# Rearranged prologue, tail transforms moved, two loads moved in an attention and spectral kernel

## What was changed

Seven things are changed.

- The prologue loads the identity (128 x 128) first, then the input, then the weights, and the rest of the constants behind the weights. The fillers (`keep_busy`) ahead of the means read another tensor.
- The preparation pieces of the prologue up to the last query/key piece use seven banks (three score banks and the four of the ring) instead of three.
- The four value pairs of the prologue stand behind the first four row-max units instead of ahead of them.
- In the prologue the odd half of group 0's key stack is copied by three transfers that ScalarE issues.
- The filler at the start of the tail's last part is gone, and the turn back of the last group's output stands ahead of the four leftover inverse transforms.
- `load_x` goes from step 3 to step 26, `load_residual` from step 17 to step 30.
- The first max tiles and the first `turned` use fixed banks, and the waits for banks follow.

```diff
...
 PACK_AT = 7
-RESIDUAL_AT = 17
-LOAD_AT = 3
+RESIDUAL_AT = 30
+LOAD_AT = 26
 NORM_AT = 3
...
-        EARLY_BANKS, LATE_BANKS = SCORE_BANKS, 6
+        EARLY_BANKS, LATE_BANKS = SCORE_BANKS + RING, 6
+        N_EARLY = [kind for kind, _ in PREP].index("v")
         late_banks = (ring[:, 0, :], ring[:, 1, :], ring[:, 2, :],
...
         def early_bank(no):
-            return scores[:, no % EARLY_BANKS, :]
+            if no >= N_EARLY:
+                return scores[:, (no - N_EARLY) % SCORE_BANKS, :]
+            no %= EARLY_BANKS
+            return scores[:, no, :] if no < SCORE_BANKS else ring[:, no - SCORE_BANKS, :]
...
                     n, b = n + len(RING_ORDER), b - 1
-                if isinstance(b, int) and b < -1:
-                    return None
+                if isinstance(b, int) and b < 0:
+                    return b, RING_ORDER[n]
                 if in_body(b, RING_ORDER[n]):
...
-        def max_bank(g, unit, i):
-
+        def max_bank(b, g, unit, i):
+
+            if b == 0 and g == 0 and unit < AHEAD:
+                return ring[:, i, :]
             return ring_bank(("max", (STEPS * g + unit - AHEAD) % IN_BODY, i))
...
         def turned_in(b, u):
-            return ring_bank(("turned", u))[0:HMAX, 0:P]
+            return (scores[:, 2, :] if isinstance(b, int) and b < 0 else ring_bank(("turned", u)))[0:HMAX, 0:P]
...
         BUSY = (2, 2, 1, 2, 2)
-        BUSY_LATE = {"start": 1, ("turn", 2): 1, ("mean", 0): 1, ("var", 0): 2, ("spread", 0): 2,
+        BUSY_LATE = {"start": 0, ("turn", 2): 1, ("mean", 0): 1, ("var", 0): 2, ("spread", 0): 2,
                      ("dftw", 3): 3, ("dfth", 5): 2, ("mix2", 4): 6, ("lin", 7): 4}
...
-            def stack(b, g, part_of):
+            def stack(b, g, part_of, odds=(0, 1)):
...
                 after(sp, scores_made, TILES * (NG * (b - 1) + g + 1))
-                for n, odd in itertools.product(range(len(Q_PARTS)), range(2)):
+                for n, odd in itertools.product(range(len(Q_PARTS)), odds):
                     at = 64 * odd + n * HD
...
             def prologue():
+                at, n = where["ident"]
+                sp.dma_start(cst[:, at:at + n], consts[:, at:at + n]).then_inc(constants_loaded, 16)
                 sp.dma_start(x_in[:, :, :], image(x, 0)).then_inc(x_loaded, 16)
-                sp.dma_start(cst[:, :], consts).then_inc(constants_loaded, 16)
                 mixer_loads = [
...
                     sp.dma_start(wv[rows, :, :], w_rows[:, :, 2 * C:3 * C]).then_inc(weights_loaded, 16)
+                sp.dma_start(cst[:, n:n_const], consts[:, n:n_const]).then_inc(constants_loaded, 16)
                 load_x(1)
...
                     for part_of in ("q0", "k", "q1"):
-                        stack(0, g, part_of)
+                        stack(0, g, part_of, (0,) if (g, part_of) == (0, "k") else (0, 1))
                     if g == 1:
...
                     prep_piece(0, kind, k, early_bank(no))
+                    if (kind, k) == ("qk", 11):
+                        prep_taken(act, 0, "qk", 7)
+                        act.wait_ge(stack_ones, 1)
+                        for n in range(len(Q_PARTS)):
+                            at = 64 + n * HD
+                            act.dma_start(k_stack[at:at + HD, 0:2, :].bitcast(F32),
+                                          qk_parts[64 + 32:P, K_PARTS[n], 1, :].bitcast(F32)
+                                          ).then_inc(stacked[0], 16)
...
         def _(dve):
-            def take_max(slot, g, unit, i):
+            def take_max(slot, b, g, unit, i):
                 half, hp, qt, odd, which = max_unit(unit, i)
...
                 nc.vector.tensor_reduce(row_max[:, which, m:m + 1],
-                                        max_bank(g, unit, i),
+                                        max_bank(b, g, unit, i),
                                         AX.X, ALU.max).then_inc(max_taken, 1)
...
                     for i in range(4):
-                        take_max(0, 0, unit, i)
+                        take_max(0, 0, 0, unit, i)
                     if unit == HUNITS:
-                        split_shift(0, 0, 0, turned_in(0, IN_BODY - 3))
+                        split_shift(0, 0, 0, turned_in(-1, IN_BODY - 3))
...
                     for tile in tiles[:2]:
-                        take_max(tile[0], *tile[2:])
+                        take_max(*tile)
                     for piece, *job in jobs_of(b, u, MID, prep, post, prep_piece, post_piece):
...
                     for tile in tiles[2:]:
-                        take_max(tile[0], *tile[2:])
+                        take_max(*tile)
                     if u in shift_steps(prep):
...
                 of, (which, *what) = held
+                if isinstance(of, int) and of < 0:
+                    pe.wait_ge(max_taken, 4 * (AHEAD - 1) + RING_NO[entry] % RING + 1)
+                    return
                 if which == "max":
...
-                bank_free(body, ("max", u, i))
+                if body == -1:
+                    after(pe, max_taken, no + 1 - RING)
+                else:
+                    bank_free(body, ("max", u, i))
                 rows = slice(64 * odd, 64 * odd + KQ)
-                mm(max_bank(g, unit, i),
+                mm(max_bank(b, g, unit, i),
                    q_stack[rows, g, half, hp, P * qt:P * (qt + 1)],
...
                 pe.wait_ge(max_joined, halves(b, g, half) + 1)
-                bank_free(body, ("turned", u))
+                if body != -1:
+                    bank_free(body, ("turned", u))
+                else:
+                    prep_taken(pe, 0, "v", 7)
                 nc.tensor.transpose(turned_in(body, u), full_max[:, :],
...
                 pe.wait_ge(constants_loaded, 16)
-                for no, (kind, k) in enumerate(PREP):
+                for no, (kind, k) in enumerate(PREP[:N_EARLY]):
                     if no >= EARLY_BANKS:
                         prep_taken(pe, 0, *PREP[no - EARLY_BANKS])
+                    if kind == "mean":
+                        pe.wait_ge(constants_loaded, 32)
                     if (kind, k) == ("qk", 0):
...
                     if (kind, k) == ("turn", 2):
-                        keep_busy(BUSY[1])
+                        keep_busy(BUSY[1], inv_all)
                     if kind == "mean":
...
                 keep_busy(BUSY[4])
-                pe.wait_ge(cleared, 6)
-                pe.wait_ge(ones_set, 1)
+                for kind, k in PREP[N_EARLY - EARLY_BANKS:N_EARLY]:
+                    prep_taken(pe, 0, kind, k)
                 for unit in range(AHEAD):
...
                         max_tile(-1, u, 0, 0, 0, unit, i)
+                    if unit < 4:
+                        no = N_EARLY + 2 * unit + 1
+                        if unit > 0:
+                            for kind, k in PREP[no - 1 - SCORE_BANKS:no - SCORE_BANKS + 1]:
+                                if kind == "v":
+                                    prep_taken(pe, 0, kind, k)
+                        prep_pair(0, *PREP[no], (early_bank(no - 1), early_bank(no)))
                     if unit == HUNITS:
                         turn_shift(-1, u, 0, 0, 0)
+                pe.wait_ge(cleared, 6)
+                pe.wait_ge(ones_set, 1)
                 for kind, k in PREP[-EARLY_BANKS:]:
...
+            def turn_back():
+                pe.wait_ge(o_by_token, 4)
+                for t in range(NT // 2):
+                    for half in range(2):
+                        last = mm(scores[ROWS * half:ROWS * (half + 1), 2, P * t:P * (t + 1)],
+                                  o_tokens[:, t + NT // 2 * half, :, :].rearrange("p h d -> p (h d)"),
+                                  ident, start=True, stop=True)
+                last.then_inc(o_turned_back, 1)
+
             def tail():
...
                 for n, (kind, k) in enumerate(late):
+                    if (kind, k) == ("idftw", 0):
+                        turn_back()
                     if n >= RING:
...
                     post_taken(pe, b - 1, kind, k)
-                pe.wait_ge(o_by_token, 4)
-                for t in range(NT // 2):
-                    for half in range(2):
-                        last = mm(scores[ROWS * half:ROWS * (half + 1), 2, P * t:P * (t + 1)],
-                                  o_tokens[:, t + NT // 2 * half, :, :].rearrange("p h d -> p (h d)"),
-                                  ident, start=True, stop=True)
-                last.then_inc(o_turned_back, 1)
                 keep_busy(BUSY_LATE["start"])
```

## What the kernel has to compute

```python
def reference(x, w_qkv, w_o, w1, b1, w2, b2, bias_w, bias_b):   # argument names shortened
    x = x + _L0_conv_ref(_gn(x), w_qkv, w_o)
    x = x + _L1_conv_ref(_gn(x), w1, b1, w2, b2, bias_w, bias_b)
    return x

# _gn: group norm over 32 groups of 6 channels, all pixels of an image
# _L0_conv_ref: attention over the n = 1024 pixels, 12 heads of 16
    attn = jnp.einsum('bhqd,bhkd->bhqk', q, k) * scale
    attn = jax.nn.softmax(attn, axis=-1)
    out = jnp.einsum('bhqk,bhkd->bhqd', attn, v)
    ...
    out = out @ w_o
# _L1_conv_ref: spectral mixer in 4 blocks of 48 channels
    bias = x @ bias_w.T + bias_b
    xf = jnp.fft.rfftn(xb, axes=(1, 2), norm='ortho')
    ...
    out = jnp.fft.irfftn(xc, s=(H, W), axes=(1, 2), norm='ortho')
    return out + bias
```

## Where the time went without the edit

| what | value |
|---|---|
| median of three runs (lowest, highest) | 1496.27 us (1491.05, 1497.83) |
| the profiled execution: time, span | 1497.2 us, 1495.3 us |
| mean granted TensorE clock over the span | 0.977 |
| PE, DVE, ACT, POOL busy | 95%, 77%, 68%, 13% |
| first row-max matmul, first score matmul | 50.18 us, 81.22 us |
| the body's last output matmuls end | 1418.27 us |
| granted clock in 0 to 15 us, 20 to 30 us, 35 to 50 us, 55 to 80 us | 1.00, 0.50, 1.00, 0.50 |

### Its profile

One profiled execution on the slowest core, in us unless ns is written; L12 is line 12 of the kernel. 1 busy time (PEld: TensorE's weight loads), 2 busy tenths in 40 slices (PEclk: granted clock), 3 DMA queues, 4 the chain that ended last, 5 costly groups with the idle time before them and its releaser, 6 DMA issues.

```text
span 1495.3 us, 27421 instructions
## 1 busy us (share of the span) xinstructions
PE 1425.8 (95%) x9986; PEld 683.4 (46%) x9986; DVE 1158.1 (77%) x2155; ACT 1009.6 (68%) x2018; POOL 187.5 (13%) x277
## 2 busy tenths in 40 slices
PE   7699989899999999999999999999999999999988
PEld 4344333444545454444445454444545454434455
DVE  3687888788798878998798878998799978988041
ACT  1055777577776777677776777677777777677712
POOL 2000000130010300130010400121000400030000
PEclk7789999999999999999999999999999999999999
DMA  4430312313323414413322414413323324311213
GB/s 115 75 65 2 86 33 60 63 55 79 86 70 72 97 52 82 108 48 83 88 65 68 103 50 89 107 42 79 87 56 67 98 55 88 86 50 45 62 43 87
DMA packets 100463, 106.37 MB, mean 71 GB/s; under 512 B 24745, under 2 KB 77417, under 8 KB 100329
## 3 DMA queue, kind: packets, MB, share of 16 engines
q1 hardware_dynamic: 98616, 103.19, 30.1%
q10 hardware_dynamic: 1712, 1.43, 0.4%
HBM read 26.99 MB, written 6.67 MB: 23 GB/s over the span
## 4 chain that ended last, share of the span: by engine, by line
PE 79%; DVE 7%; DMA 6%; POOL 2%; issue 2%; SPq 2%; ACT 1%; ACTq 0%; DVEq 0%; POOLq 0%
PE o_acc L1288 21%; PE ring L1267 15%; PE scores L1235 14%; PE ring L1311 10%; DVE row_max L1033 5%; DMA inv_all<-inv_rows 4%; PE ring L1300 3%; PE ring L1424 2%; PE ring L1411 2%; PE ring L1417 2%; PE ring L1403 2%; PE scores L1311 1%; SPq L703 1%; POOL inv_all L577 1%; PE ring L1322 1%
## 5 line engine op out<-in xcount | busy, mean ns | idle before, releaser
L1033 DVE TENSOR_REDUCE row_max<-ring 128x1 f32<-128x512 f32 x1536 | 974.8, 682 | 181.6 <-PE ring L1267 175.2
L930 ACT ACTIVATE probs<-scores 128x512 f32<-128x512 f32 x1536 | 828.8, 600 | 271.1 <-PE scores L1235 270.2
L1267 PE MATMUL ring<-k_stack,q_stack 48*128 48x512 f32 x1536 | 589.1, 465 | 27.5 <-DVE row_max L1033 24.9
L1235 PE MATMUL scores<-q_stack,k_stack 50*128 50x512 f32 x1536 | 594.2, 460 | 2.6 <-DMA q_stack<-shift 1.3
L1288 PE MATMUL o_acc<-probs,v_aug 128*18 128x512 f32 x3072 | 407.5, 603 | 2.4 <-ACT probs L930 1.2
L1235 PEld LDWEIGHTS scores<-q_stack,k_stack 50*128 50x128 f32 x1536 | 244.0, 186 | 317.6 <-ACT probs L930 300.5
L1267 PEld LDWEIGHTS ring<-k_stack,q_stack 48*128 48x128 f32 x1536 | 246.1, 188 | 147.1 <-DVE row_max L1033 99.2
L577 POOL TENSOR_TENSOR inv_all<-o_raw,inv_all 128x1024 f32<-128x1024 f32 x23 | 54.5, 2371 | 585.8 <-DMA inv_all<-inv_rows 585.8
L1288 PEld LDWEIGHTS o_acc<-probs,v_aug 128*18 128x18 f32 x3072 | 51.9, 96 | 123.2 <-issue 87.8
L1311 PE MATMUL ring<-xt,w_qk 64*128 64x256 f32 x504 | 62.3, 379 | 0.0
L1311 PEld LDWEIGHTS ring<-xt,w_qk 64*128 64x128 f32 x504 | 48.8, 186 | 9.0 <-DVE row_max L1033 3.8
(11 more groups left out here) (158 smaller groups left out, 1097.8 us busy)
## 6 DMA issues: line engine op xcount, KB each, us to landing
q_stack<-qk_parts SPq DMA_DIRECT2D x288, 64.0 KB, 2.2
k_stack<-qk_parts SPq DMA_DIRECT2D x144, 128.0 KB, 4.2
inv_all<-inv_rows SPq DMA_DIRECT2D x23, 512.0 KB
rows_b<-rows_a SPq DMA_DIRECT2D x122, 96.0 KB, 2.8
x_in<-in_x_dram SPq DMA_DIRECT2D x8, 768.0 KB, 5.0
x_res<-in_x_dram SPq DMA_DIRECT2D x8, 768.0 KB, 4.7
spec_b<-spec_a SPq DMA_DIRECT2D x60, 102.0 KB, 2.3
o_t<-inv_all SPq DMA_DIRECT2D x184, 32.0 KB, 1.9
```

The source lines that it names most:

```text
L930: nc.scalar.activation(probs[:, GH * (s % 2) + h, :], scores[:, n % SCORE_BANKS, :], ACT.Exp, scale=SCALE).then_inc(probs_made, 1)
L1033: nc.vector.tensor_reduce(row_max[:, which, m:m + 1], max_bank(g, unit, i), AX.X, ALU.max).then_inc(max_taken, 1)
L1235: mm(scores[:, n % SCORE_BANKS, :], k_stack[rows, 2 * g + hp, P * kt:P * (kt + 1)], q_stack[rows, g, half, hp, :], start=True, stop=True). ...
L1267: mm(max_bank(g, unit, i), q_stack[rows, g, half, hp, P * qt:P * (qt + 1)], k_stack[rows, 2 * g + hp, HALF * which:HALF * (which + 1)], st ...
```

## Expected

TensorE was taken as nearly always busy in the body, with time won ahead of it, in its few waits and behind it. Prologue 9, tail 2, body 2.5: 13.5 us, so 1483 us from 1496.3 us, range 1476 to 1491 us.

## Measured

Change in run time: -1.4%.

| | before | after |
|---|---|---|
| median of four runs each | 1496.88 us (1491.05 to 1497.83) | 1474.86 us (1474.24 to 1477.2) |
| ratio of after to before, 95% interval | | 0.9855 (0.9824 to 0.9887) |
| the profiled execution: time, span | 1497.2 us, 1495.3 us | 1474.24 us, 1472.4 us |
| mean granted clock of that execution | 0.977 | 0.986 |
| first query/key matmul | 21.81 us | 20.45 us |

The kernel became 22.0 us faster by the medians, 22.9 us by the spans of the profiled executions. By the marks in the table 15.8 us of those were won ahead of the first score matmul, 4.4 us from there to the last copy of the attention output, and 2.7 us behind it.

A forecast was written before the change was run, and what follows sets the result against it.

The forecast's parts named there:

- The start of the query/key stage: Prologue: with the identity sent first, the first transposes start earlier, but the group means need the rest: 1 us gained.
- The query/key stage: Prologue: with seven banks the six query/key pairs run back to back, 13.5 us instead of 20.0 us: 6 us gained.
- From the pairs to the first row-max matmul: Prologue: value pairs and filler moved behind first row-max units uncover the key-stack wait, copies landing 5 us later: 3 us gained.
- The value pairs under the row maxima: Prologue: under the row maxima, which VectorE bounds, the four value pairs nearly hide; 1 us taken off the gain.
- The body: Body: projections wait 6.3 us for o_t, behind the input load; moving that load to turn 26 wins 2.5 us.
- The tail: Tail: the 1.09 us of turning back and the 1.05 us filler leave the chain: 2 us won.
- The strongest way to the other side: Prologue into body: half clock covers value pairs and 15 us further; body loses 8 us or more, time near 1499 us.

## Review

### Why the prediction had the direction right and the size too small

The forecast was 1483 us, 13.5 us faster than 1496.3 us; measured were 1474.86 us, 22.0 us faster and below the range, which ended at 1476 us. The main cause of the gain is the query/key stage of the prologue, six pairs of products of twelve matmuls each, which fell from 20.0 us to 8.0 us in the profiled executions. TensorE puts its results into banks and may use a bank again only when another engine has read it; with seven banks instead of three it goes from pair to pair without waiting for VectorE. Half clock below is a granted clock of 0.50, full clock 1.00. With three banks put back alone, the kernel took 1485.2 us, 9 us more by the ratios to the kernel before (0.9916 against 0.9855, intervals that just overlap); with seven banks alone in the kernel before, it took 1490.84 us against 1496.85 us and its stage 9.6 us instead of 20.0 us.

- **The start of the query/key stage, forecast 1 us earlier.** It came 1.4 us earlier, 20.45 us against 21.81 us, but the order of the loads is not all of it. Where the clock was full up to 16.4 us or longer, the stage began at 20.45 to 20.91 us with the new order (four kernels) and at 21.16 and 21.22 us with the old; where the half clock began sooner, at 15.7 and 16.05 us, it began at 21.60 us and 21.81 us. So the order is worth 0.2 to 0.8 us in like executions. With the old load order put back alone, the kernel took 1476.76 us, a difference that the runs cannot tell from none.
- **The query/key stage, forecast 6 us shorter. This is the term that was mis-sized.** It became 12.0 us shorter. The sum was 3 x 2.93 + 3 x 1.57 = 13.5 us, three pairs at half clock and three at full clock; against 20.0 us that is 6.5 us, entered as 6. Two things in it were wrong. First, back to back the pairs overlap and each takes 8.0 / 6 = 1.33 us at full clock; 1.57 us is a lone pair from its first start to its last end, and the next pair starts before that end. Second, the forecast kept the half clock of the kernel before for half of the stage: in the changed kernel's profiled execution the clock was 1.00 throughout, since its half clock had come and gone at 16.4 to 19.9 us, ahead of the stage. That was that execution's luck: in the five other kernels with seven banks the clock was low for the first 3 to 5 us, and the stage took 9.5 to 10.2 us. The clock is the smaller part: by estimate from these rows, at full clock throughout, three banks would take 6 x (1.57 + 1.09) = 16.0 us and seven take 8.0 us, so 8 us are the banks' and the 4 us up to 20.0 us are three pairs at 2.93 us instead of 1.57 us. What held the clock low for 17.1 us in the kernel before stays open.
- **From the pairs to the first row-max matmul, forecast 3 us won.** It was 0.2 us: 8.35 us before, 8.13 us after. This step failed too. The wait that the forecast named did appear, but it is longer: the last copy of the key stack was to land 5 us after the pairs ended, and it landed 7.9 us after. The 5 us held for the slow pairs of the kernel before, where it landed 4.7 us after their end. There the key copies were issued from 4.0 us ahead of that end; the faster pairs ended just as the issuing of these copies began. The last copy was in flight from 29.98 to 36.4 us, and copies of the query stack were issued beside it from 30.34 us on. With the value pairs put back ahead, the first row-max matmul came 1.6 us later behind the pairs and no wait for the key stack was left: most of their time is time that the copies need anyway.
- **The value pairs under the row maxima, forecast to cost 1 us.** The stretch to the first score matmul became 2.2 us shorter, 28.9 us against 31.0 us. The forecast left out a part of the diff: in the prologue the row-max tiles now use the four ring banks in turn, where their old positions skipped banks that other pieces have in the body. With those positions put back alone the stretch took 31.9 us, and TensorE waited 6.5 us in it for reductions instead of 0.3 us. That is worth 3 us in the trace and more than pays for the value pairs; the medians do not resolve it. The price of the value pairs themselves was near the forecast: 0.7 us, from 28.2 us with them ahead of the row maxima to 28.9 us.
- **The body, forecast 2.5 us won.** 4.4 us in the profiled executions. The reason was right: the waits for o_t fell from 6.3 us to 0.9 us, and with the old steps put back alone they were 5.4 us. The price was not foreseen: the input load at step 26 stands ahead of row copies of the spectral part, and TensorE waited 5.3 us for those. The size hangs on the clock, which differs in the body from execution to execution. Three kernels had the same 24 us at half clock between 100 and 130 us: the two with the new steps had bodies of 1331.4 and 1334.4 us, the one with the old steps 1339.5 us, so the steps are worth 5 to 8 us in like executions, one trace each.
- **The tail, forecast 2 us won.** 2.7 us: from the last copy of the attention output to the end 77.0 us before and 74.3 us after. The number is near, the path was not as forecast. The filler (1.05 us) left the chain, but the turn back (1.02 us) only moved ahead of the inverse transforms and stayed on it: from that last copy to the projections it was 8.2 us before and 7.2 us after, and the same in the other kernels with the old and with the new tail. That is 1.0 us. The other 1.7 us lie behind the projections, where the kernel before had two half-clock stretches of 3.4 us and the changed one had none. Two of the kernels with the new tail had one such stretch and took 75.7 us; the other four took 74.2 to 74.5 us. So the change is worth 1 us there, and the rest went with the clock.
- **The strongest way to the other side**, a half clock that lasts through the value pairs and 15 us into the body, did not happen in that length. The wait for the key stack did come with a half clock, from 33.5 to 40.3 us, and the first value pair took 2.15 us instead of 1.25 us. Then the clock was full again, and low from 50.6 to 71.0 us, under the reductions and 5.6 us into the body (6.5 us before).

Against the spans (22.9 us) the forecast of 13.5 us missed by 9.4 us: 6.0 us too little in the query/key stage, 3.2 us in the row-max stretch, 1.9 us in the body, 0.7 us in the tail and 0.4 us at the start, less 2.8 us too much for the key stack. Against the medians it missed by 8.5 us. Part of the 22.9 us may belong to the clock of the two profiled executions and not to the change: the 1.7 us of the tail and some of the 4 us of clock in the query/key stage.

### What to carry to other kernels

Where a stage waits a fixed 1 us for its banks after each short burst, count the stage anew as the busy time of back-to-back work, at the interval at which overlapped groups follow each other and not at the length of a lone one. Before work is moved out from in front of a wait, ask when the next thing's data lands, and ask it of the new schedule: the faster stage ended before its copies were under way, and of 8.4 us of work moved away 0.2 us were won. Work that is moved from one place of a serial chain to another is still on the chain, as the turn back was. And read a diff for bank numbers: a rotation that skips banks cost 3 us on a stretch of 44 tiles, with no change in work.

### What the runs showed of the hardware

The granted clock of one piece of program differs from execution to execution. The mean clock of the changed kernel's four executions was 0.978 to 0.986. At 20 to 24 us, in the same code, it was 1.00 in the changed kernel's profile, 0.61 and then 0.53 in the kernel with the value pairs put back, and 0.50 in the one with the old load steps. In the body, low stretches between 100 and 130 us amounted to 3.4 us (changed kernel) and to 24 us (three kernels with a single part put back). By the Trainium skill, page "TensorE: Matmul & The Clock Gate", section "Part 1: The HAM clock gate", the number of slow matmuls at a kernel's start varies between runs of the same kernel with the phase of the gate; the traces here do not show it at the start, where the clock was 1.00 up to 15 us in all eight, but they show such a difference later: the first low stretch began at 15.7 to 21.1 us and lasted from 3.4 to 17.1 us.

A wait of TensorE cost more than its own length. In the changed kernel TensorE waited from 1001.3 us to 1005.95 us for a row copy that was issued at 997.55 us and took 8.3 us to land, against a median of 2.8 us. The input load (issued at 989.00 us, 9.8 us to landing) and copies of the query and key stacks were in flight around it. How much of the 8.3 us each of them caused is not shown, but the slowest row copy of the body took 3.6 to 4.1 us in the three kernels with the old steps and 5.9 to 9.3 us in the five with the new. In the wait, at 1002.9 us, the clock fell to half, until 1009.7 us; by estimate, the 3.8 us of work at half clock behind the wait cost 1.9 us more. Windows of all engines around it:

```profile
1000.00:1002.00 2.00, 1.28 (x10) 0.13 (x8) 1.97 (x5) 1.08 (x3) 0.00 (x0) 1.00 1.04 145
1002.00:1004.00 2.00, 0.00 (x0) 0.00 (x0) 0.03 (x1) 0.00 (x0) 0.00 (x0) 0.72 1.07 142
1004.00:1006.00 2.00, 0.05 (x1) 0.08 (x1) 0.00 (x0) 0.00 (x0) 0.00 (x0) 0.50 0.49 63
1006.00:1008.00 2.00, 2.00 (x10) 2.00 (x11) 0.00 (x0) 0.02 (x1) 0.00 (x0) 0.50 0.61 153
```

It came once in the seven images of that execution, and once, 5.5 us long, in the kernel with the old order of first loads, where the clock fell to half as well; in the three other kernels with the new steps, the waits of this kind were at most 0.5 us in all.

Splitting the key copies over two issuing engines did not bring the stack in sooner. With the split, the last copy landed 7.9 us after the pairs ended; in the kernel before with seven banks alone, where SyncE issued all six, it landed 8.0 us after. ScalarE issued its last copy at 29.98 us, 1.5 us after the pairs' end, where SyncE alone had come to its last one 3.0 us after, but the copy took 6.4 us to land instead of 5.0 us. No run has the split put back alone. The Trainium skill, page "Trainium Kernel Development and Optimization", section "Key Constraints", says that transfers issued from several engines share the same 16 DMA engines and that issuing from more than one saves only issue time. The trace agrees: the DMA share of the changed kernel in 30 to 37 us was at or near 1.
